# A recurrent scan retiled: by value index instead of by key block, with a ring of twelve slots

## What was changed

The states are tiled by value index: a tile is now one value of each head by all four key blocks, 128 partitions by (4 key blocks x 128 tokens). Decay and r need no copies by block: the decay of a half is written once to a PSUM bank in the tile's own layout. v goes to DRAM as whole rows of 512, shifted by one token, in one transfer in place of four. The ring has twelve slots, four of them in xT and qT, which other layers use at other times; TensorE sums four tiles with 512 columns to a product, and gives four slots back at once. The last decay is applied to the carried states by GpSimd, four tiles at a time. All orders are new; those of VectorE, ScalarE and GpSimd are left out here, as are the bookkeeping of semaphores and the order of the parameters on the host.

```diff
-RING = 8
+RING = 12
...
 TENSOR_ORDER = (
-    "xt0 w1b0 w1a0 xv0 xk0 xw0 pv0 pk0 pd10 cv0 xt1 xr0 xg0 pd20 pr0 w1b1 pg0 w1a1 red0.0-2 xv1 xk1 xw1 pv1 pk1 "
-    "red0.3-7 xr1 cv1 cf0 red0.8-9 pd11 xg1 pd21 red0.10 pr1 red0.11-13 guest0.0 red0.14-15 pg1 red1.0 ot0 red1.1-2 "
-    "guest0.1 wo0 red1.3 guest0.2 red1.4-6 yt0 red1.7-9 guest0.3 red1.10-11 fk0 red1.12-15 cf1 fr0 ot1 fv0 wo1 lxt0 "
-    "lk0 yt1 lq0 fk1 fr1 fv1 lv0 lxt1 lk1 lq1 lv1 ",
-    "xt0 w1a0 w1b0 xv0 xw0 xk0 pv0 pd10 xt1 cv0 pd20 pk0 xr0 xg0 w1b1 pr0 w1a1 pg0 xv1 xk1 red0.0-2 xw1 pv1 red0.3-5 "
-    "xr1 pd11 red0.6-7 pk1 cv1 red0.8-9 xg1 pd21 cf0 red0.10-11 pr1 red0.12-15 guest0.0 ot0 cf1 red1.0 guest0.1 "
-    "red1.1-4 pg1 red1.5-8 guest0.2 wo0 red1.9-11 guest0.3 yt0 red1.12-15 ot1 fk0 wo1 fr0 yt1 fv0 fk1 cxt0 fr1 fv1 "
-    "cs0 cxt1 cs1 ct0 ca0 ct1 ca1 ",
+    "xt0 w1a0 w1b0 xv0 xk0 xw0 pv0 pk0 xt1 cv0 xr0 pd10 xg0 pd20 pr0 pg0 w1a1 xv1 w1b1 xk1 xw1 pv1 red0.0 cv1 pd11 "
+    "cf0 xr1 pk1 red0.1 xg1 pr1 pd21 red0.2 guest0.0 red0.3 pg1 ot0 red1.0 guest0.1 wo0 guest0.2 cf1 guest0.3 yt0 "
+    "red1.1-2 fk0 red1.3 fr0 ot1 fv0 wo1 lxt0 lk0 yt1 lq0 fk1 fr1 fv1 lv0 lxt1 lk1 lq1 lv1 ",
+    "xt0 w1a0 xv0 xk0 xw0 pv0 w1b0 pd10 xt1 pd20 xr0 cv0 xg0 w1a1 pk0 pr0 w1b1 xv1 xw1 pg0 xk1 xr1 pv1 red0.0 pd11 "
+    "cv1 pk1 red0.1-2 pd21 xg1 cf0 pr1 red0.3 guest0.0-1 cf1 guest0.2 red1.0 ot0 pg1 red1.1 wo0 guest0.3 red1.2 yt0 "
+    "red1.3 ot1 fk0 wo1 fr0 yt1 fv0 fk1 fr1 cxt0 fv1 cs0 cxt1 cs1 ct0 ca0 ct1 ca1 ",
 )
...
 SYNC_ORDER = (
-    "w0.0-1 st0 ld0.0-7 w0.2 ld0.8-10 w0.5 w0.7 w0.4 ld0.11-15 w0.6 st1 ld1.0-3 w0.3 ld1.4-15 ",
-    "st0 ld0.0-15 st1 ld1.0-15 ",
+    "st0 w0.0 ld0.0-10 w0.2 ld0.11-13 st1 ld0.14-15 w0.1 ld1.0-3 w0.5 ld1.4-5 w0.6 ld1.6-10 w0.3 ld1.11-14 w0.4 "
+    "ld1.15 w0.7 ",
+    "st0 ld0.0-14 st1 ld0.15 ld1.0-15 ",
 )
...
-    v_rows = nc.dram_tensor("v_rows", [2, TT, E, P], F32, kind="Internal").ap()
+    v_rows = nc.dram_tensor("v_rows", [2, TT, P, NC * P], F32, kind="Internal").ap()
...
         gated_o, dev, gate, key_in = ((cm(part(NC * P)), second) for second in (m[3], ruk, m[2], m[1]))
-        ring = [part(4 * P).rearrange("p (q t) -> p q t", q=4) for _ in range(RING)]
+        ring = [cm(part(NC * P)) for _ in range(8)] + [v[:, 2 * i:2 * i + 2, :].rearrange("p c (k t) -> p (c k) t", k=TT)
+                                                        for v in (xT, qT) for i in range(2)]
 
         kept = taken[0]
-        vT = part(NC * (T + 1)).rearrange("p (c t) -> p c t", c=NC)
-        dec = [part(NC * (P + 1)).rearrange("p (c t) -> p c t", c=NC) for _ in range(TT)]
+        v_before = [part(NC * P) for _ in range(TT)]
+        rates = [cm(part(NC * P)) for _ in range(TT)]
+        last_decay = part(NC)
+        zero_col = part(NC)
 
         gb = (mix0, m[0])
...
-        wrep = [bank[3], bank[4]]
+        decays = [bank[3], bank[4]]
...
 
                 def store_v(layer, h):
 
+                    if nth(layer, h) == 0:
+                        sp.wait_ge(s["edge"], 2)
                     sp.wait_ge(s["v"], up(nth(layer, h)))
-                    if (layer, h) == (0, 0):
-                        sp.wait_ge(s["edge"], 3)
-                    for q in range(4):
-                        rows = v_rows[layer, h, q:q + 1, :]
-                        to = bass.AP(rows.tensor, rows.offset, [[4 * P, 32], [P * P, NC], [1, P]])
-                        sp.dma_start(to, vT[32 * q:32 * q + 32, :, span(h)]).then_inc(s["v_stored"], 16)
-
-                def load_v(layer, h, *groups):
-
-                    for g in groups:
-                        c, jg = g // 4, g % 4
-                        i = nth(layer, h) * NG + g
-                        if g == 0:
-                            sp.wait_ge(s["v_stored"], 64 * up(nth(layer, h)))
-                        if i >= RING:
-                            sp.wait_ge(s["reduced"], i - RING + 1)
-                        rows = v_rows[layer, h, c * P + 4 * jg:c * P + 4 * jg + 1, :]
-                        spread = bass.AP(rows.tensor, rows.offset, [[0, S], [S * P, HT], [1, 4 * P]])
-                        sp.dma_start(ring[g % RING].rearrange("p q t -> p (q t)"), spread).then_inc(s[f"v_ring{g % RING}"], 16)
+                    sp.dma_start(v_rows[layer, h], v_before[h]).then_inc(s["v_stored"], 16)
+
+                def load_v(layer, h, g):
+
+                    i, q, jg = nth(layer, h) * NG + g, g % 4, g // 4
+                    if g == 0:
+                        sp.wait_ge(s["v_stored"], 16 * up(nth(layer, h)))
+                    if i >= RING and g % 4 == 0:
+                        sp.wait_ge(s["reduced"], (i - RING) // 4 + 1)
+                    rows = v_rows[layer, h, 32 * q + jg:32 * q + jg + 1, :]
+                    spread = bass.AP(rows.tensor, rows.offset, [[0, S], [4 * NC * P, HT], [1, NC * P]])
+                    sp.dma_start(flat(ring[i % RING]), spread).then_inc(s[f"v_ring{i % RING}"], 16)
 
                 def scan_loads(layer):
...
                             i = pe.matmul(b, cpT[:, k, :], cvals[:, k, :], start=(k == 0), stop=(k == TT - 1))
                     i.then_inc(s["dense"], 1)
 
-                def reduce_states(layer, h, g):
-
-                    n, c, jg = nth(layer, h), g // 4, g % 4
-                    if g == 0:
+                def reduce_states(layer, h, jg):
+
+                    n = nth(layer, h)
+                    if jg == 0:
                         if n > 0:
                             pe.wait_ge(s["o_read"], n)
                         if n == 2:
                             pe.wait_ge(s["l_new"], 2)
-                    pe.wait_ge(s["rs"], NG * n + g + 1)
+                    pe.wait_ge(s["rs"], NG * n + 4 * jg + 4)
                     for q in range(4):
-                        i = pe.matmul(O[32 * q:32 * q + 32, c * P:(c + 1) * P], red[:, jg, :], ring[g % RING][:, q, :],
+                        i = pe.matmul(O[32 * q:32 * q + 32, :], red[:, jg, :], flat(ring[(NG * n + 4 * jg + q) % RING]),
                                       start=(jg == 0), stop=(jg == 3))
                     i.then_inc(s["reduced"], 1)
...
                         act.activation(oP, cm(d), ACT.Copy).then_inc(s["v_raw"], 1)
                     elif j == "cv":
-                        act.activation(vT[:, :, span(h, 1)], cm(d), ACT.Copy).then_inc(s["v"], 1)
+                        k = act.activation(cm(v_before[h])[:, :, 1:P], cm(d)[:, :, 0:P - 1], ACT.Copy)
+                        if h == 0:
+                            k = act.activation(cm(v_before[1])[:, :, 0:1], cm(d)[:, :, P - 1:P], ACT.Copy)
+                        k.then_inc(s["v"], 1)
+                        act.activation(uv[h], cm(d), ACT.Copy).then_inc(s["v_kept"], 1)
                     elif j == "pk":
                         act.activation(kT[:, :, span(h)], cm(d), ACT.Copy).then_inc(s["k"], 1)
                     elif j == "pd1":
                         act.activation(th[h][DD:2 * DD, 1, :], d[DD:2 * DD, 0:P], ACT.Tanh).then_inc(s["tanh_d"], 1)
                     elif j == "pd2":
-                        new = dec[h][:, :, 1:P + 1]
                         for c in range(NC):
-                            i = act.activation(new[:, c, :], d[:, c * P:(c + 1) * P], ACT.Exp, bias=pars[layer][:, DECAY, c:c + 1])
+                            i = act.activation(rates[h][:, c, :], d[:, c * P:(c + 1) * P], ACT.Exp, bias=pars[layer][:, DECAY, c:c + 1])
                         i.then_inc(s["ew"], 1)
+                        if n == 0:
+                            act.wait_ge(s["edge"], 2)
+                        act.activation(cm(decays[h])[:, :, 0:1], zero_col.unsqueeze(2), ACT.Copy)
                         act.wait_ge(s["ew"], up(n))
-                        act.activation(new, new, ACT.Exp, scale=-1.0).then_inc(s["decay"], 1)
+                        if h == 0:
+                            act.activation(last_decay.unsqueeze(2), rates[0][:, :, P - 1:P], ACT.Exp, scale=-1.0)
+                        act.activation(cm(decays[h])[:, :, 1:P], rates[h][:, :, 0:P - 1], ACT.Exp, scale=-1.0).then_inc(s["decay"], 1)
                     elif j == "pr":
                         act.activation(rT[h], cm(d), ACT.Copy).then_inc(s["r"], 1)
...
 
-                def next_decay(layer, h, c):
-
-                    n = nth(layer, h)
-                    if c == 0:
-                        act.wait_ge(s["decay"], up(n))
-                        act.wait_ge(s["edge"], 2)
-                    if NC * n + c >= 2:
-                        act.wait_ge(s["scanned"], NG * n + 4 * (c - 1))
-                    act.activation(wrep[c % 2].rearrange("p (q t) -> p q t", q=4),
-                                   dec[h][:, c:c + 1, 0:P].broadcast_to([P, 4, P]), ACT.Copy).then_inc(s["wrep"], 1)
-
                 def carry_state(layer, g):
 
                     act.wait_ge(s["scanned"], NG * nth(layer, 0) + g + 1)
-                    act.activation(carry[:, g, :].unsqueeze(2), ring[g % RING][:, :, P - 1:P], ACT.Copy,
```

(88 more changed lines are left out.)

## The computation

```python
def step(s, rkvw):                                  # 256 steps; 32 heads; s is 16 x 16 in each head
    r_t, k_t, v_t, w_t = rkvw
    a = k_t[..., :, None] * v_t[..., None, :]
    out = jnp.einsum('bhi,bhij->bhj', r_t, u * a + s)
    s = a + w_t[..., :, None] * s                   # a decay for each key index i
    return (s, out)
_, out = jax.lax.scan(step, s0, rkvw)               # then a norm by head, a gate, out @ Wo.T, a feed-forward part
```

## The kernel as it stood

| what | us |
|---|---|
| time, median of 3 runs (lowest to highest) | 451.48 (451.07 to 454.0) |
| the profiled execution's own time, and the span of its slowest core | 451.82, 450.0 |
| PE busy in the span | 387.7 (86%) |
| DVE busy | 245.9 (55%) |
| ACT busy | 154.9 (34%) |
| POOL busy | 116.2 (26%) |

### Its profile

The page is one execution under the profiler, slowest core; times in us unless marked ns, Lnnn a source line. Parts: engine busy times, 40 slices in busy tenths (PEclk is TensorE's granted clock), DMA queues, the critical chain, the costliest instruction groups (busy, mean ns, idle before and its releaser), DMA issues.

```text
span 450.0 us, 6591 instructions; the slowest of 8 cores (440.2 to 450.0 us)
## 1 busy us (share of the span) xinstructions
PE 387.7 (86%) x2558; PEld 281.5 (63%) x2558; DVE 245.9 (55%) x451; ACT 154.9 (34%) x366; POOL 116.2 (26%) x161
## 2 busy tenths in 40 slices
PE   0897894698599999899899999999977986798995
PEld 0896784483365856444576887448977875546552
DVE  4345985689974212777512000135469889995512
ACT  2042422253123413866723323011524353315121
POOL 1004846584502020000001000000078759610000
PEclk9999896979999999999999999999996999888999
DMA  7988988861994086200002054706662573300001
GB/s 191 300 295 177 257 186 219 184 168 32 223 335 152 13 277 186 94 2 1 1 1 93 14 174 116 258 0 193 210 183 72 133 192 100 92 1 0 1 0 47
DMA packets 31103, 58.21 MB, mean 129 GB/s; under 512 B 2240, under 2 KB 4672, under 8 KB 31072
## 3 DMA queue, kind: packets, MB, share of 16 engines
q1 hardware_dynamic: 31072, 57.79, 45.4%
HBM read 56.21 MB, written 1.57 MB: 128 GB/s over the span
## 4 chain that ended last, share of the span: by engine, by line
PE 57%; DVE 17%; DMA 10%; ACT 5%; issue 4%; SPq 3%; POOL 2%; DVEq 0%; ACTq 0%; POOLq 0%
PE banks L421 14%; PE banks L427 12%; DVE region L1161 7%; PE banks L687 6%; PE banks L699 6%; DMA region<-v_rows 5%; DMA v_rows<-region 4%; DVE region L1171 3%; PE banks L578 3%; PE banks L432 3%; ACT region L855 2%; PE banks L602 2%; SPq L328 2%; PE banks L613 2%; PE banks L624 2%
## 5 line engine op out<-in xcount | busy, mean ns | idle before, releaser
L421 PE MATMUL banks<-region,slot 128*128 128x128 f32 x640 | 87.6, 303 | 14.7 <-POOL region L951 10.0
L421 PEld LDWEIGHTS banks<-region,slot 128*128 128x128 f32 x640 | 84.8, 218 | 17.9 <-issue 17.6
L1161 DVE TENSOR_TENSOR_SCAN region<-banks,region 128x512 f32<-128x512 f32 x64 | 76.7, 1212 | 21.9 <-POOL region L964 16.8
L427 PE MATMUL banks<-slot,region 128*128 128x512 f32 x112 | 51.6, 611 | 3.1 <-DVE region L1080 3.1
L968 POOL TENSOR_TENSOR region<-region 128x512 f32<-128x512 f32 x32 | 41.1, 1285 | 19.5 <-DMA region<-v_rows 19.5
L1171 DVE TENSOR_TENSOR region<-region,banks 128x512 f32<-128x512 f32 x64 | 41.7, 672 | 2.4 <-ACT region L826 2.1
L964 POOL TENSOR_TENSOR region<-region 128x508 f32<-128x508 f32 x32 | 40.4, 1264 | 0.0
L427 PEld LDWEIGHTS banks<-slot,region 128*128 128x128 f32 x112 | 21.2, 195 | 28.2 <-issue 27.4
L945 POOL TENSOR_TENSOR lnbuf<-lnbuf,nhalf 128x1 f32<-128x1 f32 x8 | 4.4, 550 | 111.3 <-DVE lnbuf L1030 111.2
L557 PE MATMUL banks<-region,small 128*32 128x128 f32 x512 | 22.1, 282 | 12.6 <-DVE region L1171 12.6
L1208 DVE CUSTOM_DVE_ANT_0 region<-banks,maskb 128x512 f32<-128x512 f32 x32 | 20.8, 689 | 18.1 <-PE banks L602 17.7
(11 more groups left out here) (142 smaller groups left out, 532.1 us busy)
## 6 DMA issues: line engine op xcount, KB each, us to landing
region<-v_rows SPq DMA_DIRECT2D x64, 256.0 KB, 6.2
slot<-in_l_w SPq DMA_DIRECT2D x8, 1024.0 KB, 6.9
slot<-in_r_wv SPq DMA_DIRECT2D x2, 1024.0 KB, 9.1
slot<-in_r_wk SPq DMA_DIRECT2D x2, 1024.0 KB, 10.6
slot<-in_r_wr SPq DMA_DIRECT2D x2, 1024.0 KB, 12.8
slot<-in_r_wg SPq DMA_DIRECT2D x2, 1024.0 KB, 12.4
slot<-in_r_wo SPq DMA_DIRECT2D x2, 1024.0 KB, 11.2
slot<-in_r_wfv SPq DMA_DIRECT2D x2, 1024.0 KB, 10.7
```

The source lines that it names most:

```text
L421: i = pe.matmul(dst[:, o * P:(o + 1) * P], w[:, c, o * P:(o + 1) * P], v[:, c, :], start=(c == 0), stop=(c == NC - 1))
L427: i = pe.matmul(dst, v[:, c, :], w[:, c, :], start=(c == 0), stop=(c == NC - 1))
L1161: dve.tensor_tensor_scan(states, wrep[c % 2], states, 0.0, ALU.mult, ALU.add).then_inc(s["scanned"], 1)
```

## Forecast, written ahead of the run

The prediction took feeding of the scans, with no single engine full, to bound the recurrent blocks: 451.5 - 12 (better feeding) + 2 (sums in fours) = 441.5 us; expected 441 us, range 431 to 452 us.

## Measured

Change in run time: +2.1%.

The kernel takes 462.53 us in the median (lowest 460.18), against 452.32 us for the kernel before in the same comparison: a ratio of 1.0206, with a 95% interval of 1.0138 to 1.0274. It is slower by about 2% and outside the forecast range.

A forecast was written before the change was run, and what follows sets the result against it.

The forecast's parts named there:

- Feeding the scan is what limits the block, not an engine: Recurrent blocks: no engine is full; scans wait 15.9 us in the first block and 6.0 us in the second.
- One store, issued earlier, and twelve slots save 12 us: Both recurrent blocks: better feeding saves 8 us of scan waits, 1 us from the first store, 3 us in the second block.
- 2 of them lost again: End of each block: sums in fours leave 0.7 us behind the last product, about 1 with a wait, 2 in all.
- The first block, put at 9 us: First recurrent block: 8 of the 15.9 us of scan waits saved, plus 1 us from its first store.
- the second, put at 3: Second recurrent block: half of the 6.0 us that its scans wait is saved, 3 us.
- Each read goes on costing what it cost: Reads of v: left at their old cost without saying so; no term of the sum changed it.
- The first block's second store at the price of its first, 3.12 us: First block: the second store falls from 7.86 to 3.12 us on the chain, giving 4.7 us.
- Late weights moved back in the queue are a help: Load queue: late weights moved behind the single store help feed the scans; no size of its own.
- The feared way to slower, sums of 512 columns that no longer overlap: TensorE sums: 29.6 us a block against 11.4, half exposed, ending near 470 us; slower by over 1% had 0.09.

## Afterwards

### Why the prediction was wrong

The forecast was 441 us, a gain of about 10 us from feeding the scan better; the kernel took 462.53 us, 2% more than before. The step that failed is one that the sum held without saying so: each read of v was to go on costing what it had cost, and in the new tiling the reads became slower, which cost 27 us. The price of the second store failed with it: forecast at 3.12 us, it took 10.8.

**The main cause is where the reads of v fall in DRAM, and it is shown.** The new tiling takes four reads in a row from starts 64 KB apart, where the old one took them 2 KB apart; in both, the eight pieces of one read stand 8 KB apart. With only the starts exchanged, so that reads in a row are 2 KB apart again (this permutes the values of v), the new kernel took 435.7 us, 0.960 of the kernel before instead of 1.021. With the rows stored 2,560 bytes apart instead of 2,048 (wide rows, from here on) and nothing else changed, it took 430.1 us, 0.952. With the starts of the old kernel's reads put 64 KB apart, that one rose to 1.045. So the spacing costs the new kernel 462.5 - 435.7 = 27 us (the ratios give the same), more than the 18 us that the change gains without it. What it does inside the memory the runs don't show. They show its effect: packets of 124 ns in the mean against 111 with wide rows, and reads that land after 9.5 us in the median against 7.1 with the starts exchanged and 5.8 with wide rows. One regularity can be worked out from the addresses: with pieces 8 KB and starts 64 KB apart, all 32 pieces of four reads in a row begin at the same place modulo 8 KB; with starts 2 KB apart, or with pieces 10 KB apart, they begin at four or more such places. The kernels here that lost time have the first pattern and the others the second, but no run was made to test this account.

Nearly all of the loss falls in the first block. From the issue of its first store to the start of its last sum it took 109.7 us on the slowest core, 83.1 with the starts exchanged, and 99.9 in the kernel before; the second block took 87.9, 90.8 and 88.8 us. The first block's queue also carries eight other loads, mostly weights, and its DMA engines were busy for 0.75 to 0.94 of the time from 40 to 140 us, against 0.17 to 0.78 from 330 to 410 us in the second. That slow reads cost most where the DMA engines are nearly full fits these numbers; no run tests it alone.

By the Trainium skill, the page DMA: Bandwidth & Descriptors, section Latency and other measured facts, row pitches at large powers of two slow DMA copies between HBM tensors, and padding a pitch of 4 MiB by 4 KiB gives the full rate back; the page names pitches of 512 KiB and more, and calls aliasing of memory channels an inference. The traces here agree in kind, at far smaller steps: 64 KB from read to read and 8 KB from piece to piece, cured by 512 bytes a row.

Point by point, with the step of the forecast first:

- *Feeding the scan is what limits the block, not an engine.* Held in the first block. There the scans' waits rose from 15.9 to 23.8 us and the block from 99.9 to 109.7; with reads 2 KB apart again the waits fell to 5.6 us and the block to 83.1. It did not show in the second block, where the waits rose from 6.0 to 13.9 us and the block took 87.9 us, against 88.8 before. And with wide rows VectorE was busy for all of the 20 us from 60 to 80: there an engine is the limit.
- *One store, issued earlier, and twelve slots save 12 us, 2 of them lost again.* The direction was right, and the sizes were not. With its reads 2 KB apart, as in the old kernel, the new kernel is 4.0% faster than the old, 18 us of 452.65 where 10 were forecast, and with padded rows in both it is 3.9% faster. The first block, put at 9 us, gained 16.8 us on the slowest core (99.9 to 83.1); the second, put at 3, gained nothing there (88.8 to 90.8). How the gain is shared among the single store, its earlier issue, the twelve slots and the smaller work of the engines, no run shows.
- *Each read goes on costing what it cost.* This is the step that failed, and it stood in the sum unsaid: the only price changed was that of the second store. The reads landed after 9.5 us in the median instead of 5.9 (the median of all 64, counted the same way), and their addresses cost 27 us. They carry the same bytes in packets of the same 2 KB, so nothing in the rows of the kernel before warned of it; the new row index, 32 q + jg in place of c and jg, did.
- *The first block's second store at the price of its first, 3.12 us.* This failed too. It was issued earlier, at 60.7 us, but took 10.8 us to land, more than the 8.6 us of the four parts before. With the starts of the reads exchanged, and the store as it was, it took 4.5 us, so the slow reads beside it were most of its price. The first store took 3.03 us as a single transfer of whole rows, so little was won by its form. The second block's first store took 5.26 us on the slowest core, against 3.71 before.
- *Late weights moved back in the queue are a help.* They came too late, as a consequence of the slow reads. The load of l_wv, weights of the next layer, took 22.53 us behind the slow reads and TensorE waited 10.8 us for it. Issued ahead of the second half's reads, it brought the ratio from 1.021 to 1.009, about 5 us. With wide rows the wait was gone without moving it.
- *The feared way to slower, sums of 512 columns that no longer overlap.* It did not happen. All 128 sums took 12.6 + 5.3 + 5.3 = 23.2 us of TensorE, against 22.1 us for the 512 small ones before: 23.2 / 128 = 0.18 us each, against 0.46 us of a full-width product with 512 columns. By the Trainium skill, TensorEngine Tiling (Array Packing), section Key Properties, different tiles can run their products in parallel. The trace agrees, for the four tiles of 32 columns here. The 470 us that the forecast gave this way were counted from the time before, without its own gain of 10 us.

The clock fell too. Where TensorE was busy 7.85 of 20 us, from 100 to 120 us, the granted clock was 0.73 of full speed in the mean (its two levels are 1.2 and 2.4 GHz), and over the slowest core's span it was 0.943, against 0.975 with wide rows (its stretch of 60 to 80 us: 17.02 us busy, 1.00). This is inside the 27 us and not beside them. The kernel after (first fence) and with wide rows (second), by stretches (us, busy us of each engine with its instructions, granted clock, DMA share, GB/s):

```profile
60.00:80.00 20.00, 11.77 (x85) 10.27 (x85) 16.70 (x25) 5.42 (x19) 13.12 (x18) 0.79 0.94 188
...
100.00:120.00 20.00, 7.85 (x22) 4.00 (x21) 13.30 (x19) 0.84 (x2) 8.40 (x12) 0.73 0.94 182
120.00:140.00 20.00, 16.77 (x86) 9.21 (x85) 14.74 (x25) 7.84 (x19) 6.99 (x12) 0.93 0.92 284
```

```profile
60.00:80.00 20.00, 17.02 (x127) 13.29 (x120) 20.00 (x28) 6.59 (x18) 13.46 (x20) 1.00 0.94 250
```

At the same 94% of busy DMA engines, 188 GB/s are moved from 60 to 80 us in one and 250 in the other. The two stretches don't hold quite the same transfers, but they do show that a busy share near full doesn't say how much is moved.

### What to carry to other kernels

When a retiling changes which rows are read after one another, write down the start addresses of the reads that are in flight together, and not only bytes, packets and counts. Where the steps are powers of two, try a padded row first: here 512 bytes a row were worth about 31 us (a ratio of 1.021 against 0.952), against 5 us for moving a late load. A DMA share near full with fewer GB/s than elsewhere in the same trace is a sign to look for: in the kernel after, 0.94 with 182 GB/s from 100 to 120 us and 0.92 with 284 in the 20 us behind.

### What was not expected of the hardware

Steps as small as 8 KB and 64 KB matter: the same kernel, with the same packets, takes 462.5, 435.7 or 430.1 us by the addresses of the reads alone. The cores share this unevenly: in the profiled executions the spans of the eight cores reached from 437.7 to 458.4 us in the kernel after, from 440.2 to 450.0 before, and only from 421.1 to 427.0 with wide rows, so the loss on the slowest core is larger than that of most. From first store to last sum the first block took 109.7 us on the slowest core, against 99.9 before, but 102.0 against 98.1 in the median of the eight cores. Why some cores are spared is not shown.

With slow reads the issue itself slows down: the read instructions in the main region took 1,074 ns each in the median on the slowest core of the kernel after, and 598 with wide rows (in this order below; issue ns, min/median/max).

```profile
L333 SPq DMA_DIRECT2D region<-v_rows x44: 514/1074/3287, 31.7 to 397.5; - x44
```

```profile
L333 SPq DMA_DIRECT2D region<-v_rows x44: 514/598/1093, 31.0 to 365.5; - x44
```
